# Placing the output products directly behind the projection of B in TensorE's slot order

## The edit

In TensorE's body, `outputs` of the pair two slots back moves from behind `tokens` of the next pair to ahead of it, directly behind the projection of B. The waits inside both functions move along with them. No other engine's order changes.

```diff
                         project(psB, WALL[:, front, 0], p).then_inc(f_pe.sem, 1)
+                    if has_out:
+                        outputs(bo, old, go)
                     if has_back:
                         tb = pair_turn(bb, back, not a and v > 0)
                         eb, hb = back % 2, bb * (NP // 2) + back // 2
                         tokens(tb, eb, gb)
-                    if has_out:
-                        outputs(bo, old, go)
                     first(v)
```

## The computation

```python
xBCzA = layernorm(u) @ W_in.T               # x, B, C, z and A
xBC   = conv4(xBC) + conv_b                 # 4 taps along the sequence, per channel
dt    = softplus(A);  Lmat = exp(segsum(-dt))          # per chunk and head
Y_diag = einsum('bclhn,bcshn,bhcls,bcshp->bclhp', C, B, Lmat, x)
states = einsum('bclhn,bhcl,bclhp->bchpn', B, decay_to_chunk_end, x)
prevs  = scan over chunks of  S * chunk_decay + states
Y_off  = einsum('bclhn,bchpn,bhcl->bclhp', C, prevs, exp(A_cum))
y = Y_diag + Y_off + D * x
u = u + (y * silu(z + z_bias)) @ W_out.T
u = u + linear_fp4(layernorm(u))
```

## Where the time went without the edit

| What | Value |
|---|---|
| time, median of 3 | 1962.49 us |
| the profiled execution's own time, and its span | 1964.45 us, 1962.6 us |
| granted TensorE clock, mean | 0.976 |
| TensorE busy (matmuls) | 1688.8 us, 86% |
| VectorE busy | 1496.4 us, 76% |
| ScalarE busy | 1340.4 us, 68% |
| GpSimd busy | 1150.2 us, 59% |
| chain that ended last | TensorE 31%, VectorE 25%, ScalarE 14%, GpSimd 14%, issue 12%, DMA 3% |

### One profiled run, no edit

One profiled execution on the slowest core, in us unless ns is written; L12 is line 12 of the kernel. 1 busy time (PEld: TensorE's weight loads), 2 busy tenths in 40 slices (PEclk: granted clock), 3 DMA queues, 4 the chain that ended last, 5 costly groups with the idle time before them and its releaser, 6 DMA issues.

```text
span 1962.6 us, 83275 instructions
## 1 busy us (share of the span) xinstructions
PE 1688.8 (86%) x36194; PEld 1340.1 (68%) x36194; DVE 1496.4 (76%) x2687; ACT 1340.4 (68%) x2398; POOL 1150.2 (59%) x1112
## 2 busy tenths in 40 slices
PE   3878989899898998989899898989989898998863
PEld 2666767777676777767677776767767676776741
DVE  4786778787877878787787878878787887878663
ACT  5866777676767767676776767677676767767540
POOL 2454756657575565757656575665647566565632
PEclk8899999999999999999999999999999999999985
DMA  6000202021020202102020110202011020202101
GB/s 153 21 22 16 78 16 83 24 75 28 22 83 16 81 24 69 36 22 78 22 79 25 55 50 22 78 21 79 26 54 51 22 78 21 69 26 65 26 27 53
DMA packets 174052, 92.98 MB, mean 47 GB/s; under 512 B 78585, under 2 KB 169466, under 8 KB 173690
## 3 DMA queue, kind: packets, MB, share of 16 engines
q1 hardware_dynamic: 172420, 87.28, 16.0%
q10 hardware_dynamic: 1270, 0.38, 0.1%
HBM read 51.43 MB, written 36.18 MB: 45 GB/s over the span
## 4 chain that ended last, share of the span: by engine, by line
PE 31%; DVE 25%; ACT 14%; POOL 14%; issue 12%; DMA 3%; SPq 1%; ACTq 0%; DVEq 0%; POOLq 0%
PE ps L1388 14%; POOL BC L844 8%; DVE TAP L506 6%; DVE BC L503 6%; DVE MM L525 4%; ACT TAP L1085 4%; PE ps L1371 3%; PE ps L1442 3%; ACT BC L1077 3%; PE ps L1525 2%; ACT LM L1095 2%; PE ps L1508 2%; DMA yo_d<-YSB 2%; PE ps L1420 2%; POOL XW L860 2%
## 5 line engine op out<-in xcount | busy, mean ns | idle before, releaser
L844 POOL TENSOR_TENSOR BC<-BC,TAP 128x512 f32<-128x512 f32 x512 | 680.2, 1328 | 631.9 <-DVE TAP L506 627.5
L1388 PE MATMUL ps<-UT,WALL 128*128 128x260 f16 x6912 | 868.0, 275 | 83.3 <-DVE TAP L506 81.2
L1388 PEld LDWEIGHTS ps<-UT,WALL 128*128 128x128 f16 x6912 | 641.0, 98 | 223.8 <-DVE TAP L506 109.8
L1077 ACT ACTIVATE BC<-ps,PAR 128x512 f32<-128x512 f32 x512 | 397.8, 777 | 424.5 <-PE ps L1388 421.1
L503 DVE SCALAR_TENSOR_TENSOR BC<-ps,PAR,BC 128x512 f32<-128x512 f32 x512 | 381.8, 746 | 108.2 <-ACT TAP L1085 104.8
L506 DVE SCALAR_TENSOR_TENSOR TAP<-ps,PAR,TAP 128x512 f32<-128x512 f32 x544 | 403.8, 742 | 0.0
L1085 ACT ACTIVATE TAP<-ps,PAR 128x512 f32<-128x512 f32 x544 | 369.4, 679 | 0.2 <-POOL BC L844 0.2
L514 DVE TENSOR_TENSOR_SCAN SCR<-D,ps 128x144 f32<-128x144 f32 x256 | 115.7, 452 | 176.4 <-PE ps L1420 174.6
L525 DVE TENSOR_TENSOR MM<-ps,LM 128x512 f32<-128x512 f32 x256 | 176.3, 689 | 71.4 <-ACT LM L1095 70.9
L1442 PE MATMUL ps<-BC 64*64 64x64 f32 x8192 | 178.7, 224 | 49.8 <-POOL BC L844 37.1
L1442 PEld LDWEIGHTS ps<-BC 64*64 64x64 f32 x8192 | 143.8, 134 | 110.3 <-POOL BC L844 93.5
(11 more groups left out here) (150 smaller groups left out, 1913.5 us busy)
## 6 DMA issues: line engine op xcount, KB each, us to landing
yo_d<-YSB SPq DMA_DIRECT2D x256, 64.0 KB
LNU<-in_L_attn_u SPq DMA_DIRECT2D x16, 512.0 KB, 6.2
yd_d<-YSB SPq DMA_DIRECT2D x256, 32.0 KB
EU<-ecs_d SPq DMA_DIRECT2D x32, 256.0 KB
YDO<-yo_d SPq DMA_DIRECT2D x128, 64.0 KB
YDO<-yd_d SPq DMA_DIRECT2D x32, 256.0 KB
EU<-in_L_attn_u SPq DMA_DIRECT2D x16, 512.0 KB
out<-XRB SPq DMA_DIRECT2D x32, 256.0 KB, 2.2
```

What stands on the lines that cost most here:

```text
L844: g_.tensor_tensor(dst, dst, TAP[tile][:, :], ALU.add).then_inc(f_pool.sem, 1)
L1077: a_.activation(halves(dst), tap(src, 3), ACT.Identity, bias=par[:, 4:5], scale=par[:, 3:4]).then_inc(f_act.sem, 1)
L1388: i = mm(dst, w[:, k, wp, :], utp[:, k, up, cols], start=n == 0, stop=n == KT * len(PARTS) - 1, skip_group_check=quadrant)
```

## Expected

No single engine bounds the inner loop; TensorE is tied to the ring of decays, exponential, MM, C's convolution and scores. A quarter of 64 us of holes, 16 us, gave about 1978 us, range 1958 to 2002 us.

## Timing with the edit

The kernel now needs 0.67% more time.

The kernel after takes 1974.92 us (median of 4 runs, 1974.24 to 1977.11), the kernel before in the same measurement 1961.17 us: a ratio of 1.0067, 95% interval 1.0052 to 1.0082, which is 13 us more (0.0067 times 1961.17). The profiled execution took 1974.35 us, with a span of 1972.5 us.

What follows compares the result with a forecast made beforehand.

Steps and rivals of the forecast that it cites:

- the sum: Over all pairs: mean hole 0.25 us times 256 pairs, 64 us, a quarter reaching the end, 16 us, to about 1978 us.
- Everything behind comes some 0.5 us later: Slot with more inserted work: TensorE stands from 996.90 to about 997.4 us until MM is ready, delaying what follows.
- A mean hole of 0.25 us over 256 pairs, 64 us: TensorE ahead of the outputs: assumed new idle time of 0.25 us a pair, 64 us in all.
- A quarter of it reaches the end: Whole kernel: a quarter of the 64 us lengthens it, 16 us, since most holes only replace a later wait.
- The slot with little inserted work swallows its hole: Slot with little inserted work: new hole about 0.2 us, swallowed by C's projection's existing 0.35 us wait for VectorE.
- In slots where TensorE is already late, MM is ready and nothing changes: Slots where TensorE is already late: MM is ready before the outputs, so no new hole and no change.
- the transposes' own 14.9 us of waits: Rival: outputs fill the transposes' waits, new holes swallowed; up to 14.9 us back, near 1950 us; faster by over 0.2%: 0.12.

## Looking back

### Why the prediction came out as it did

The prediction was 1978 us (1958 to 2002), slower with a chance of 0.72. Measured were 1974.92 us, 13 us above the kernel before, where 16 us were forecast. The direction held, and half of the mechanism: TensorE does stand until VectorE's masked product MM is ready, and that costs time. But the standing alone is worth some 6 us and not 16, and the other 7 us came with the order of the products, for which the sum had no term. The two errors nearly made up for each other: that the total came within 3 us was luck.

The main cause: in the third slot of each block, where the projection of a few more columns stands behind the transposes and outputs, TensorE now stands until VectorE's masked product MM is ready and comes too late for what follows. Keeping the old order in that one of a block's 18 slots alone brings the ratio to the kernel before from 1.0067 down to 1.0021. MM ends 1.78 us into the slot, the transposes used to start at 1.34 us and fill that time. C's projection comes 0.70 us later; a wait for VectorE ahead of the next slot swallows 0.33 us of it, and 0.37 us go through. Over the 16 blocks the third slots grew by 5.8 us in the traces (0.59 us in the first block, nothing in the last).

Point by point:

- "Everything behind comes some 0.5 us later" in the slot with much inserted work. With only the wait for MM put ahead of the transposes it was 0.48 us; with the order changed 0.70 us. The hole was right, the order's own 0.22 us was missing. (The outputs did not quite follow "without loss" before: they started 1.93 us into that slot, and at 1.87 us where MM was ready early.)
- "A mean hole of 0.25 us over 256 pairs, 64 us." With the change the idle time ahead of the outputs grew from 29.6 to 76.0 us, 46.4 us or 0.18 us a pair. With only the wait for MM put ahead, in the old order, the idle time ahead of the transposes grew from 14.9 to 40.6 us, 25.7 us or 0.10 us a pair. So the hole was taken too large, 2.5 times by that kernel.
- "A quarter of it reaches the end", 16 us. For the hole by itself the share came near: 25.7 us of new idle time cost a ratio of 1.0031, some 6 us (0.0031 times 1966.8, the time of the kernel before in that measurement). The step that failed is that the hole was taken for the whole cost. The other half of the 13 us came with the order itself. In the third slot that half is seen on TensorE: the outputs start 0.09 us longer after MM than the transposes do when they wait for it, and the work behind follows 0.10 us later after transposes than after outputs. It goes through whole, since the hole has already used up the slack. With the path through ScalarE below and the eighth and ninth slots the order's part is 0.22 + 0.10 + 0.08 = 0.40 us a block, some 6 us over 16 blocks, an estimate from the traces beside the 7 us between the two ratios.
- The slot with little inserted work swallows its hole: yes. In the sixth slot, the one it spoke of, C's projection begins 2.87 us after B's in the mean of the twelve blocks, as before the change.
- "In slots where TensorE is already late, MM is ready and nothing changes": nearly. The eighth and ninth slots, with MM long ready, grew by 0.04 us each.
- That the transposes' own 14.9 us of waits could come back and make the kernel faster did not happen: 7.6 us of them went, and the new hole of 46.4 us was six times that.

Not foreseen was the path through ScalarE. Its copy of the transposes stands ahead of its copy of the outputs and of the layer norm; in the fourteenth slot these came 0.11 us later, and the product MM of the next slot with them, 0.10 us a block. With ScalarE's two copies exchanged in the changed kernel the fourteenth and fifteenth slots fell back from 12.65 to 12.56 us (12.55 before the change), though the whole kernel did not get faster (1.0067 again).

Of the 9.9 us between the two profiled spans (1962.6 and 1972.5 us) the twelve blocks from the third to the fourteenth give 5.8 us, 0.48 us each. The rest lies at the start and the end: from the start to the third block 1.6 us, the fifteenth block 0.8 us, the last block and the tail 1.7 us. No run separates their causes.

The engine's order made this possible: TensorE did not run the transposes, whose input was there (GpSimd's last step for it ended 1.29 us into the slot), while the outputs ahead of them waited. In the third slot it stood idle for 0.41 us ahead of the outputs, which started at 1.92 us. The Trainium skill, page "TensorE: Matmul & The Clock Gate", section "Step-by-step: what each phase is for", states that matmuls stay in program order and only weight loads are pulled ahead; the trace agrees, with those 0.41 us.

### What to carry to other kernels

On an engine with one fixed order, put first what is ready first: independent work between a producer on another engine and its consumer is what hides the producer. Judge a moved wait slot by slot, by how much slack stands behind it: here 0.48 us of delay cost 0.15 us and 0.70 us cost 0.37 us in the same slot, so a mean over all slots says little. And an idle time that grew by 46 us came with a loss of 13, since other waits shrank by 52 us.

### What the runs showed of the hardware

The outputs' first product started 0.14 us after VectorE had finished MM, the transposes 0.05 us, in the same slot (the third) of two kernels that wait for the same thing: the changed one, and the one with the old order and the wait put ahead. It was so in each of the twelve blocks from the third to the fourteenth, within 0.01 us. Why is open.

TensorE's busy time grew by 17.9 us (1688.8 to 1706.7 us) with the same 36194 products. The stretch from 200 to 1780 us, at full clock in both, has it too; first the kernel before, then the kernel after (columns: stretch and its length in us, busy us and instructions of TensorE, its weight loads, VectorE, ScalarE and GpSimd, granted clock, DMA share, GB/s):

```profile
200.00:1780.00 1580.00, 1418.99 (x31054) 1131.06 (x31051) 1251.18 (x2235) 1129.40 (x2010) 986.64 (x953) 1.00 0.17 47
```

```profile
200.00:1780.00 1580.00, 1427.51 (x30957) 1126.24 (x30947) 1249.22 (x2228) 1133.38 (x2001) 983.08 (x949) 1.00 0.17 47
```

Fewer products, more busy time, no other clock. The transposes' mean went from 279 to 288 ns. The Trainium skill, page "Perfetto Trace Analysis", section "Tensor Engine Instruction (MATMUL, LD_WEIGHTS)", says that the end of a TensorE instruction is an estimate of the profiler, not an observation; no run here can show that. So TensorE's busy time, as these profiles have it, is no measure of its work.

In the first block of the kernel after, TensorE's granted clock fell for a moment from 2.4 to 1.2 GHz, behind a wait of 2.58 us for VectorE; the kernel before waited 2.6 us at the same place and had full clock there. The stretch around it, before and then after, with the same columns:

```profile
120.50:123.90 3.40, 2.82 (x51) 2.23 (x52) 3.33 (x10) 1.22 (x2) 1.52 (x2) 1.00 0.01 1
```

```profile
120.50:123.90 3.40, 3.32 (x44) 2.19 (x44) 2.83 (x10) 0.44 (x1) 2.01 (x2) 0.56 0.00 0
```

The twelve products of one projection started 0.22 us apart in place of 0.11 us, and that slot took 6.62 us in place of 5.35 us. That is 1.3 us of the 9.9 us between the profiled spans, and nothing in the blocks from the third to the fourteenth, where the clock was 1.00 in both.
